# Attention inside a transformer layer: four narrow heads in one score bank, and an own order of units for every group of heads

**Profiler page.** One profiled execution on the slowest core, in us unless ns is written; L12 is line 12 of the kernel. 1 busy time (PEld: TensorE's weight loads), 2 busy tenths in 40 slices (PEclk: granted clock), 3 DMA queues, 4 the chain that ended last, 5 costly groups with the idle time before them and its releaser, 6 DMA issues.

```text
span 442.8 us, 7300 instructions
## 1 busy us (share of the span) xinstructions
PE 392.2 (89%) x2494; PEld 181.4 (41%) x2494; DVE 311.3 (70%) x727; ACT 227.7 (51%) x508; POOL 270.3 (61%) x243
## 2 busy tenths in 40 slices
PE   8986797999999999999989989999788589789891
PEld 2432343444434434344434533443233355455541
DVE  4686688766786776777896699886358577555547
ACT  1550153786766766766758665567575213223220
POOL 7376066387857969567568556968850644746640
PEclk9898698999999999999999999999899969999996
DMA  9486583300812403962301500000820122222127
GB/s 243 98 262 160 83 173 56 61 2 21 203 31 44 68 1 58 290 175 57 56 1 37 74 3 0 9 15 18 261 88 1 50 72 62 71 76 73 36 99 221
DMA packets 31661, 37.76 MB, mean 85 GB/s; under 512 B 5829, under 2 KB 26117, under 8 KB 31301
## 3 DMA queue, kind: packets, MB, share of 16 engines
q1 hardware_dynamic: 25578, 30.19, 28.9%
q0 software_dynamic: 2240, 4.21, 3.1%
q10 hardware_dynamic: 3808, 2.92, 2.4%
HBM read 28.84 MB, written 12.75 MB: 94 GB/s over the span
## 4 chain that ended last, share of the span: by engine, by line
PE 67%; issue 13%; DVE 12%; ACT 2%; DMA 2%; POOL 2%; SPq 1%; DVEq 0%; ACTq 0%; POOLq 0%
PE ps_slot L1067 13%; PE ps_av L1188 13%; PE ps_st L1159 12%; DVE neg_max L1430 6%; PE ps_slot L1071 5%; PE ps_st L1258 3%; PE ps_st L1011 3%; PE ps_slot L1268 3%; PE ps_st L1167 2%; PE ps_st L1260 2%; PE ps_slot L1239 2%; PE ps_slot L1219 1%; PE ps_av L1260 1%; ACT probs L958 1%; DMA q_parts<-part_all 1%
## 5 line engine op out<-in xcount | busy, mean ns | idle before, releaser
L958 ACT ACTIVATE probs<-ps_st 128x512 f32<-128x512 f32 (+3 forms) x384 | 168.8, 494 | 106.3 <-PE ps_st L1159 104.1
L1430 DVE TENSOR_REDUCE neg_max<-ps_slot 128x1 f32<-128x640 f32 (+7 forms) x184 | 176.1, 989 | 57.1 <-PE ps_slot L1071 55.0
L767 POOL TENSOR_TENSOR probs<-probs,f_all 128x960 f32<-128x960 f32 (+2 forms) x65 | 123.8, 1904 | 10.3 <-ACT probs L958 5.4
L1067 PE MATMUL ps_slot<-k_stack,q_stack 128*128 128x512 bf16 (+3 forms) x384 | 102.5, 337 | 9.3 <-DVE neg_max L1430 4.9
L1159 PE MATMUL ps_st<-q_stack,k_stack 128*128 128x512 bf16 (+3 forms) x384 | 104.4, 331 | 2.8 <-ACT probs L958 1.7
L1188 PE MATMUL ps_av<-probs,v_all 128*9 128x512 f32 (+3 forms) x768 | 80.4, 492 | 1.9 <-POOL probs L767 1.6
L764 POOL TENSOR_SCALAR_AFFINE_SELECT probs<-probs 128x512 f32<-128x512 f32 x58 | 37.2, 641 | 70.3 <-ACT probs L958 70.1
L1071 PE MATMUL ps_slot<-b_all,flip_b 128*128 128x240 bf16 (+2 forms) x288 | 67.2, 258 | 0.0
L1159 PEld LDWEIGHTS ps_st<-q_stack,k_stack 128*128 128x128 bf16 x384 | 35.1, 98 | 74.4 <-ACT probs L958 52.8
L1067 PEld LDWEIGHTS ps_slot<-k_stack,q_stack 128*128 128x128 bf16 x384 | 36.1, 99 | 44.8 <-DVE neg_max L1430 13.5
L777 POOL DMA_INDIRECT slots<-token_rows,slot_no x32 | 34.7, 1086 | 27.6 <-DVEq L1643 19.6
(11 more groups left out here) (208 smaller groups left out, 418.7 us busy)
## 6 DMA issues: line engine op xcount, KB each, us to landing
q_stack<-q_parts SPq DMA_DIRECT2D x21, 192.0 KB
slots<-in_c_rows_dram SPq DMA_DIRECT2D x4, 528.0 KB, 10.9
parts<-in_c_rows_dram SPq DMA_DIRECT2D x4, 512.0 KB, 10.7
q_stack<-parts SPq DMA_DIRECT2D x4, 512.0 KB, 5.5
k_stack<-k_parts SPq DMA_DIRECT2D x14, 128.0 KB
probs<-slots SPq DMA_DIRECT2D x6, 264.0 KB
f_all<-g_vec ACTq DMA_DIRECT2D x1, 1536.0 KB, 9.6
q_parts<-part_all SPq DMA_DIRECT2D x16, 96.0 KB, 3.7
```

Of the source, the lines that this page charges most:

```text
L767: pool.tensor_tensor(pr, pr, f_of[:, n % (H // HG), :, fo:fo + hi - lo], ALU.mult).then_inc(near_done, 1)
L958: act.activation(probs[:, u % PBUF, g, c0:512], ps_st[:, ST_NO[what] % 3, c0:512], ACT.Exp, scale=SCALE).then_inc(exp_done, 1)
L1067: pe.matmul(ps_slot[:, slot, o + lo:o + hi], q_stack[:, buf, t // MT, g, t % MT * P:(t % MT + 1) * P], k_stack[:, buf, lo // CW, g, 0:hi - ...
L1430: dve.tensor_reduce(neg_max[:, t // MT, heads[0]:heads[-1] + 1, t % MT], src, AX.X, ALU.max, negate=True).then_inc(slot_used, 1)
```

**Starting point.**

- median of 3 runs: 434.16 us (433.0 to 435.3)
- the profiled execution, first to last instruction: 442.8 us
- PE / DVE / ACT / POOL busy: 392.2 / 311.3 / 227.7 / 270.3 us
- mean granted clock of TensorE: 0.962 of full speed
- attention, first unit of row scores to last value product: 38.0 to 339.5 us
- behind the attention (last tokens, experts, fallback): 340.2 to 442.8 us

**Computes.**

```python
x = x + attention(layernorm(x))            # x: (2, 1024, 128), 16 heads of 8 columns
x = x + experts(layernorm(x))              # 8 experts, top 2, at most 512 rows each

# attention
q, k, v = heads(x @ Wq + bq), heads(x @ Wk + bk), heads(x @ Wv + bv)
q, k = rotary(q), rotary(k)
att = (q @ k.T + bias[bucket(i - j)]) / sqrt(8)   # bias depends on the distance alone
att = softmax(where(j <= i, att, -inf))
y = att @ v;  return y @ Wp + bp
```

**Change tried.**

1. `heads_of(u)` gives the heads that share a bank of turned scores: one where a head has 512 or 384 columns, two where it has 256, four where it has 128. The matmuls stay the same in number and size and are written side by side into one bank; one exponential of 512 columns takes the place of two of 256 or four of 128. A group has 38 exponentials in the place of 48. Waits, `EXTRAS` and the near product are bound to the last of these banks in place of the fourth head.
2. Row tile 1 of the row scores is one unit of four heads (1024 columns) in place of two units of two heads: 22 units a group in place of 23, one reduction less. `M_AT` follows.
3. The order is written out: `ORDER` has one string for each group of scores, with a letter for each item (S row scores, M maxima, T turned scores, A value product, Y turned sums), and each letter takes the next item of its kind. The tables of before, which had almost the same pattern in every group, go.

```diff
-SUNITS = [(0, (0, 1, 2, 3))] + [(t, hs) for t in (1, 2, 3) for hs in ((0, 1), (2, 3))] \
+SUNITS = [(0, (0, 1, 2, 3)), (1, (0, 1, 2, 3))] + [(t, hs) for t in (2, 3) for hs in ((0, 1), (2, 3))] \
     + [(t, (g,)) for t in (4, 5, 6, 7) for g in range(HG)]
-AV_LAG = 3
-AV_AT = [0, 3, 1, 0, 4, 4, 3, 2, 3, 4, 3, 2]
-S_BEFORE = [
...
-M_BEFORE = [(0, 16), (21, 54), (71, 102), (119, 150), (167, 198), (214, 245), (262, 300), (310, 342)]
+M_AT = (5, 21)
+ORDER = [
...
+    "TSTTYTSTMAAYTSTSTTTSTSASTTTSTSASTYTTSTSAASTTSTTSTAMTTSTTSAAYTSTTSTSTTSTASTTTSAA",
...
+def heads_of(u):
+
+    n = max(1, 256 // (CW - first_col(*UNITS[u])) * 2)
+    return [tuple(range(g, g + n)) for g in range(0, HG, n)]
...
 def attention_plan():
...
+    for letter in "".join(ORDER):
+        what = {"S": scores, "M": maxima, "T": turned, "A": values, "Y": ends}[letter].pop(0)
+        out.append(what)
+        if letter == "T":
+            n, u, b = what[1:]
+            for g in heads_of(u)[b]:
+                out += EXTRAS.get((NU * n + u, g), [])
+        elif letter == "A" and what[2] in (CH - 1, NU - 1):
+            out.append(("EVAC", what[1], int(what[2] == NU - 1)))
...
+                    src = ps_st[:, ST_NO[what] % 3, 0:len(heads) * (CW - c0)]
+                    act.activation(probs[:, u % PBUF, heads[0]:heads[-1] + 1, c0:512],
+                                   src.rearrange("p (g c) -> p g c", g=len(heads)), ACT.Exp,
                                    scale=SCALE).then_inc(exp_done, 1)
...
                     pe.wait_ge(exp_done, i - 2)
-                    pe.matmul(ps_st[:, i % 3, c0:512], k_stack[:, n % NBUF, kt // CH, g, kt % CH * P:(kt % CH + 1) * P],
-                              q_stack[:, n % NBUF, qb, g, c0:512],
-                              start=True, stop=True).then_inc(scores, 1)
+                    for j, g in enumerate(heads_of(u)[b]):
+                        mm = pe.matmul(ps_st[:, i % 3, j * w:(j + 1) * w],
+                                       k_stack[:, n % NBUF, kt // CH, g, kt % CH * P:(kt % CH + 1) * P],
+                                       q_stack[:, n % NBUF, qb, g, c0:512], start=True, stop=True)
+                    mm.then_inc(scores, 1)
```

75 lines of the change are left out of this document (22 added, 53 removed), and 8 rows, old and new, of the table S_BEFORE.

**After the run.** Run time went down by 3.9%.

The changed kernel takes 418.02 us (median of 4 runs, 413.8 to 419.64), the kernel before beside it 434.27 us; the ratio is 0.9607, with a 95% interval of 0.9553 to 0.9662. On the 434.16 us that the forecast started from that is 417.1 us, 17 us less, where 9.7 us less were forecast and 417.5 was the low end. Two more comparisons on other chips gave 0.9556 (0.9484 to 0.9627) and 0.9582 (0.9535 to 0.963). The sign was right and the size was not: about 60% of it was forecast.

What follows compares the result with a forecast made beforehand. PE was taken to bound the steady groups. Joins -4.2 -0.2, moved row scores -3.1 +0.5, waits -4.0 +2.5, exponentials -0.2 and start -1.0 sum to -9.7 us: 434.2 to 424.5 us, range 417.5 to 432.5.

Steps and rivals of the forecast that it cites:

- What bounds the kernel: Steady groups: only PE is near its limit, and a group can gain at most 2.0 us from better waiting.
- Joins: Value products side by side: 0.20 us saved per join, 4.2 us in groups 0 to 6 and 0.2 in group 7.
- Row scores moved: Row scores leave DVE's busy stretch in group 5, the shift ending under POOL's work in group 7: -3.1 us, +0.5 cost there.
- signs in group 5: Expected profile: DVE under 85% in group 5's second half, PE's waits for neg_max mostly gone there, clock 1.00 from 104 to 306 us.
- Waits: PE's waiting from 104 to 300 us, about 19 us: 4.0 taken off (bounds 0 and 9), +2.5 for new ring waits.
- Fewer exponentials: 80 fewer exponentials on ACT: hidden by PE in groups 0 to 6, -0.2 us in group 7.
- One unit for row tile 1: One reduction less a group saves DVE 0.15 us, covered by PE's work outside group 5: 0.
- Start: Up to 104 us: value products fill in at group 0's second maxima and the clock may stay up; -1.0 us (-3 to +2).
- Tail: After the last value product, code and order unchanged: 0; sign: within 1 us of 102.6 from the last turned sums.
- Only the joins: Rival: reordered waits give nothing and moved row scores only move the waiting; about 430 us, chance 0.22.
- No better: Rival: joins pay 0.09 us each, and new waits eat that and the moved work; 432 to 436 us, chance 0.10.
- The slower one: Rival: TensorE waits for the maxima's DMA in groups 0, 6 and 7 and returns at low clock; 441 us, chance 0.06.

**Why the prediction was off, step by step.**

*What bounds the kernel* held: TensorE in all groups, DVE and POOL in groups 4 to 6, POOL into group 7. The estimate that a steady group could gain at most 2.0 us from waiting held too (1.5 of 1.8 us were gained). Group 2 came out at 29.19 us, under the 30.0 to 31.0 that were to show it: its work fell by 1.3 us where the joins alone give 0.6, and nearly all of its waiting went. Part of that is bookkeeping, since the new order moves units over the bounds of the groups: group 1 shortened by 0.9 us only, and the groups 1 to 3 together by 4.7, 1.6 each.

*Joins* (-4.4): the size of one is right. Behind a value product of 512 columns the next value product starts 0.86 us later and another matmul 0.98; with the entry of 0.09 that is 0.21 in the trace. The two of 512 and 256 columns that close group 2 are in this row, 1.48 us to their end like the pair in the earlier trace rows:

```profile
152.44 1.48 PE L1160 MATMUL ps_av<-probs,v_all 128*9 128x512 f32 x16
153.85 0.39 PE L1130 MATMUL ps_st<-q_stack,k_stack 128*128 128x512 bf16 x1
```

Undone, they cost 3.9 us of work and 2.7 of time. For 22 joins the value taken says 4.4 us. By the Trainium skill's drain of 128 cycles (TensorE: Matmul & The Clock Gate, Part 2) they would be 2.3, an estimate. The work is nearer to the first and the time to the second, because the edit also gave back waiting, which the sum had not allowed for. Of the "1.9 us for two of 512 to the next matmul" that were to show it there are three cases in the changed kernel's first profile, at 145.27, 174.84 and 207.32 us, each 1.84 us.

*Row scores moved* (-3.1, +0.5): right by the trace. From group 7's first turned scores to the second value product, work rose from 6.3 to 8.9 us, the stretch fell from 10.35 to 9.75, and its waiting from 4.0 to 0.9. POOL's chain beside it, is now 15.5 us, between these two rows (start to the end of the second):

```profile
277.43 0.65 POOL L731 TENSOR_SCALAR_AFFINE_SELECT probs<-probs 128x512 f32<-128x512 f32 x1
...
290.74 2.23 POOL L734 TENSOR_TENSOR probs<-probs,f_all 128x960 f32<-128x960 f32 x1
```

The "+0.5" was not needed. The signs in group 5 failed: DVE is busy 10.5 of 11.0 us from 241 to 252, not under 85%, because it holds the blocked copies, PE still waits 1.73 us behind a maximum there, and the clock did not stay at 1.00. Group 6 shortened by 3.7 to 3.8 us against the second profile of before, over the 1.5 to 3 that were written.

*Waits* (-4.0 taken, +2.5 against): this is the step that failed most. "From 104 to 300 us" waiting fell from 18.1 to 10.1 or 9.6 us, so -8 to -8.5, twice the 4.0 that were taken off and near their bound of 9; net of the +2.5 the sum had -1.5. And "a denser order has new waits at the rings that no row shows: +2.5": in the changed kernel there are none that can be found. They exist: in the new order with single banks they are 15.2 us. They are what the shared banks take away.

*Fewer exponentials* (-0.2, "hidden by PE"): the same failure seen from the other side. I priced the exponential by ACT's busy time, of which there was enough free, and not by the ring of three banks, where a bank is held for 0.27 us by a product of 0.06. Priced in the old order, where other units stood between the heads, the edit is worth nothing or less, which the experiments show (1.0118 and 1.005). Priced in the order that it comes with it is 15.5 us. Two edits that each earn 0.5% or lose 1% alone make 4% together, and a sum over edits, each against the kernel before, can't show it.

*One unit for row tile 1* (0): +1.5 us in the old order. In the new one it was not tried apart.

*Start* (-1.0, bounds -3 and +2): group 0 and what is ahead of it fell by 3.5 and 7.8 us against the second profile of before; and the clock stayed up. The windows around the second maxima in the changed kernel's first profile, for the earlier trace rows:

```profile
66.00:70.00 4.00, 3.72 (x30) 1.98 (x31) 3.52 (x5) 2.20 (x5) 2.81 (x3) 1.00 0.28 80
70.00:74.00 4.00, 4.00 (x28) 2.25 (x26) 3.42 (x7) 3.38 (x7) 1.16 (x1) 1.00 0.85 124
```

and in the second profile of before:

```profile
66.00:70.00 4.00, 2.53 (x17) 1.52 (x16) 3.13 (x5) 1.97 (x5) 2.74 (x3) 0.72 0.02 5
70.00:74.00 4.00, 3.87 (x22) 1.80 (x22) 3.60 (x5) 0.77 (x2) 2.20 (x3) 0.85 0.57 129
```

PE, busy 1.65 of 4 us there in the first profile of before, is busy 3.7, and the clock of 1.00 is the same in the changed kernel's second profile. The kept traces settle the mechanism: between 67 and 75 us the clock falls to 0.50 in all six profiles of kernels with the old order in group 0, and in none of the ten with the new one. The size was wrong: 1.0 was taken, 1.8 with the four joins, and the three profiles of the changed kernel have 7.8, 3.5 and 5.9, all over the bound of 3. Part of their spread goes with a fall of the clock where group 0 begins: in the second profile it is 0.50 and 0.65 in the two stretches of 4 us from 48 us on, in the first 1.00.

*Tail* (0): 97.9 and 99.4 against 98.2 in the second profile of before. The 102.6 that the text named as its sign was an exception of one execution.

*The sum.* Up to the end of group 0 the terms had -1.8 and -3.5 to -7.8 came; in groups 1 to 6 they had -8.0 (17 joins, the moved row scores, the waits) and -13.3 to -13.9 came, by the second profile of before; in group 7 +0.1 and -0.9. The rest of the difference to the 16 to 17 us of the medians is the tail and the spread of single executions. So two terms were too small, the waits with the shared banks in them, and the start. The bounds taken together had 414.7, under the 417.1 that came; it was put aside as "not likely all at once".

*The rivals.* Only the joins (430): the steady groups shortened by much more. No better (432 to 436): out by the time. The slower one had the wrong place. Even the place that was shown for it stood behind DVE and not behind a transfer: TensorE waits 0.88 and 1.48 us for maxima at 67.7 and 69.9 us in the first profile of before. The maxima's DMAs hold PE 0.2 to 0.4 us each in groups 6 and 7, and no fall of the clock follows. But the mechanism, "waits and comes back at the low clock", did appear, behind DVE in group 5, where the three profiles of the changed kernel differ by up to 2.4 us.
